# Down projection by token halves, three of four feature chunks by seven block products

**Trace summary.** The page is one execution under the profiler, slowest core; times in us unless marked ns, Lnnn a source line. Parts: engine busy times, 40 slices in busy tenths (PEclk is TensorE's granted clock), DMA queues, the critical chain, the costliest instruction groups (busy, mean ns, idle before and its releaser), DMA issues.

```text
span 1924.8 us, 33642 instructions; the slowest of 8 cores (1922.2 to 1924.8 us)
## 1 busy us (share of the span) xinstructions
PE 1886.2 (98%) x11872; PEld 1051.3 (55%) x11872; DVE 962.3 (50%) x1824; ACT 616.3 (32%) x893; POOL 258.5 (13%) x629
## 2 busy tenths in 40 slices
PE   6999999999999999999999999999999999999998
PEld 2688766666665444444444444444447644444467
DVE  0687644444446666666666666666635501103034
ACT  0111288888886122222222222222214300000003
POOL 2000133333332000000000000000001000000001
PEclk9999999999999999999999999999999999999999
DMA  9955623333325366666677666666668774646458
GB/s 151 165 90 88 111 64 88 79 78 78 79 58 97 60 103 106 103 103 102 108 110 110 105 104 102 107 108 106 106 88 192 152 140 88 153 86 153 88 146 270
DMA packets 92147, 212.98 MB, mean 111 GB/s; under 512 B 11920, under 2 KB 51856, under 8 KB 86032
## 3 DMA queue, kind: packets, MB, share of 16 engines
q0 software_dynamic: 34704, 148.55, 45.0%
q1 hardware_dynamic: 57280, 62.27, 14.5%
HBM read 301.12 MB, written 30.93 MB: 173 GB/s over the span
## 4 chain that ended last, share of the span: by engine, by line
PE 95%; DMA 2%; DVE 1%; issue 1%; ACT 1%; POOL 0%; DVEq 0%; SPq 0%; ACTq 0%; POOLq 0%
PE PS L522 95%; DMA AR<-xkv 2%; DMA AR<-wmt 1%; ACT AR L1458 0%; POOL AR L1541 0%; DVE AR L1161 0%; DVE AR L1100 0%; DVE mv L1131 0%; DVE stat L1176 0%; DVE AR L934 0%; ACT AR L1532 0%; DVE rcp L1154 0%; POOL AR L1614 0%; DVE AR L1106 0%; DVE AR L1124 0%
## 5 line engine op out<-in xcount | busy, mean ns | idle before, releaser
L522 PE MATMUL PS<-AR 128*128 128x512 bf16 (+3 forms) x11216 | 1824.8, 321 | 26.3 <-DMA AR<-WkT 15.9
L522 PEld LDWEIGHTS PS<-AR 128*128 128x128 bf16 x11216 | 995.0, 98 | 834.3 <-issue 53.1
L1458 ACT ACTIVATE AR<-PS,negc 128x1024 bf16<-128x1024 f32 (+7 forms) x384 | 323.2, 865 | 90.1 <-PE PS L522 76.5
L1321 DVE TENSOR_TENSOR a_b<-PS,AR 128x512 f32<-128x512 f32 (+1 forms) x16 | 9.5, 621 | 283.0 <-PE PS L522 272.8
L1614 POOL TENSOR_TENSOR AR<-AR,maskb 128x128 bf16<-128x128 bf16 x256 | 112.2, 439 | 189.8 <-ACT AR L1458 167.6
L1253 DVE TENSOR_TENSOR AR<-AR,PS 128x512 f32<-128x512 f32 x58 | 39.9, 687 | 157.1 <-PE PS L522 157.1
L1525 ACT ACT_TABLE_LOAD x1 | 1.3, 1283 | 348.8 <-DVE mv L1385 348.8
L1488 ACT COPY AR<-PS 128x512 f32<-128x512 f32 x58 | 33.7, 580 | 227.4 <-PE PS L522 227.4
L1470 ACT CAST a_b<-PS 128x512 bf16<-128x512 f32 x116 | 62.2, 589 | 88.6 <-PE PS L522 88.6
L1583 POOL DMA_DIRECT2D AR<-WupT x58 | 30.6, 531 | 336.9 <-PE PS L522 336.5
L1583 POOL DMA_DIRECT2D AR<-WgateT x58 | 30.6, 532 | 319.4 <-PE PS L522 305.3
(11 more groups left out here) (128 smaller groups left out, 1067.7 us busy)
## 6 DMA issues: line engine op xcount, KB each, us to landing
AR<-WupT POOLq DMA_DIRECT2D x64, 512.0 KB, 6.7
AR<-WgateT POOLq DMA_DIRECT2D x64, 512.0 KB, 8.5
AR<-WdownP POOLq DMA_DIRECT2D x32, 1024.0 KB, 11.2
AR<-xkv POOLq DMA_DIRECT2D x6, 2048.0 KB, 18.6
AR<-WqT POOLq DMA_DIRECT2D x16, 512.0 KB, 5.8
AR<-xtok SPq DMA_DIRECT2D x16, 512.0 KB, 3.7
scr_h<-AR SPq DMA_DIRECT2D x32, 256.0 KB, 2.4
out<-AR SPq DMA_DIRECT2D x16, 512.0 KB, 5.4
```

The lines of the kernel that those rows point to most:

```text
L522: return nc.tensor.matmul(o, lhsT, rhs, start=start, stop=stop, skip_group_check=True)
L1458: a.activation(ebuf[:, :, cs:], sps[:, :, cs:], AF.Exp, bias=negc[:, 0:1], scale=INV_SQRT_D).then_inc(sem["exp"], 1)
```

**Starting point.**

| what | value |
|---|---|
| time, median of 3 | 1926.85 us (1926.14 to 1927.24) |
| the profiled execution, its span | 1924.8 us (cores 1922.2 to 1924.8 us) |
| TensorE busy | 1886.2 us, 98% |
| VectorE busy | 962.3 us, 50% |
| ScalarE busy | 616.3 us, 32% |
| DMA moved | 212.98 MB, mean 111 GB/s |
| HBM read, written | 301.12 MB, 30.93 MB |
| TensorE in the chain that ended last | 95% |
| load of a Wdown piece, 1024 KB, to landing | 11.2 us |

**Computes.**

```python
x = layernorm(x + attention(x))          # 2 x 4096 x 2048, 16 heads, 4 KV heads, causal
u = fwht(x * SU_ug) / 64
up, gate = u @ W_up.T * ws_up, u @ W_gate.T * ws_gate      # 8192 features each
d = fwht(silu(gate) * up * SU_dp) / 64   # Hadamard over 8192
y = d @ W_down.T * (Wscale_dp * 64)      # 8192 -> 2048
x = layernorm(x + y)
```

**Patch.** The 1024 tokens are done in two halves (p), each against four chunks of 512 features (c). In chunks 0 to 2 of a half, blocks of 256 tokens, half the 8192 inner features and 256 outputs are multiplied by seven products, each with its own PSUM bank, accumulated over 8 pieces. VectorE makes five weight sums for each piece and five token forms for each piece of a half; ScalarE and VectorE combine the seven banks at the end of a chunk. Chunk 3 of each half is plain. GpSimd has Wdown cast to bf16 in DRAM during attention and up and gate; both halves read it from there, through three buffers. The rows of the second half wait in DRAM and come into `bt[0]` during chunk 3 of the first half. Of the second stage, 24 matmuls run beside the last gate unit, the rest in the chunks. Tiles 0 to 3 are normalised and stored during chunks 1 and 2 of the second half.

```diff
+EARLY = 24
+P_ORDER = (4, 2, 5, 1, 7, 3, 6)
+BANK_OF = {4: 0, 2: 4, 5: 2, 1: 5, 7: 3, 3: 1, 6: 6}
+FORM_ORDER = (2, 5, 1, 7, 6)
+CHUNKS = [(p, c) for p in range(2) for c in range(4)]
...
+            def seven_chunk(q):
+                p, c = CHUNKS[q]
+                at = second_at(p) if c == 0 else {}
+                for g in range(8):
+                    n = 8 * q + g
+                    w, ws = wp[rotation(n) % 3], wps[sums_number(n) % 2]
+                    pe.wait_ge("wd_sums", 5 * (sums_number(n) + 1))
+                    for k, m in enumerate(P_ORDER):
+                        for x in at.get((g, k), []):
+                            second(x)
+                        if (q, g, k) == (0, 0, 2):
+                            pe.wait_ge(*second_done(EARLY - 1))
+                            first_stage(NU - 1, 7)
...
+                        if m in FORM_ORDER:
+                            pe.wait_ge("forms", 5 * (8 * p + g) + FORM_ORDER.index(m) + 1)
+                        if g == 0:
+                            product_bank(q, m)
+                        for tp in range(2):
+                            for j in range(4):
...
+                                inst = mm(bank(BANK_OF[m], 256 * tp, 256 * tp + 256), a_, b_,
+                                          g == 0 and tp == 0 and j == 0, g == 7 and j == 3)
...
+            def down_sums(n):
...
+                dv.wait_ge(f"wd{rotation(n) % 3}", 16 * (rotation(n) // 3 + 1))
+                if k >= 2:
+                    dv.wait_ge("down_mark", piece_end(piece_of_sums(k - 2)))
...
+                v.tensor_tensor(S[1], B11_, B22_, ALU.add).then_inc(sem["wd_sums"], 1)
+                v.tensor_tensor(S[6], B11_, B12_, ALU.add).then_inc(sem["wd_sums"], 1)
+                v.tensor_tensor(S[7], B21_, B22_, ALU.add).then_inc(sem["wd_sums"], 1)
+                v.tensor_tensor(B21_, B21_, B11_, ALU.subtract).then_inc(sem["wd_sums"], 1)
+                v.tensor_tensor(B12_, B12_, B22_, ALU.subtract).then_inc(sem["wd_sums"], 1)
...
+            forms(0, 0, (7, 6))
+            for q in range(7):
+                for g in range(8):
+                    if seven((n + 1) // 8) and n < 55:
+                        down_sums(n + 1)
+                    if (q, g) == (0, 0):
+                        first_out(NU - 1, 7)
+                    if q:
+                        rest(q - 1, g)
+                    if q == 0 and g < 7:
+                        forms(0, g + 1)
...
+                if seven(q):
+                    combine(q)
...
+            def cast(k):
+                g_.dma_start(scr_wd[k][:, :], WdownP[k][:, :]).then_inc(sem["cast"], 16)
...
+            for n in range(3, 56):
+                gp.wait_ge("down_mark", piece_end(n - 3))
+                wd_load(n)
+            for g in range(8):
+                gp.wait_ge("down_mark", piece_end(48 + g))
+                g_.dma_start(
+                    wlast.rearrange("p (s r) -> p s r", s=4)[:, :, g * 1024:(g + 1) * 1024],
+                    scr_wd[24 + g].rearrange("p (s r) -> p s r", s=4)).then_inc(
+                    sem[f"wd_last{g}"], 16)
```

More of the change, by code:

```diff
@@ L214 @@
 Q_ORDER = list(range(8, 16)) + list(range(8))
[L215 to L297, removed]
@@ new lines, with seven, chunk_marks, mark_base @@
+EARLY = 24
[3 more added lines that the diff above has]
+CHUNKS = [(p, c) for p in range(2) for c in range(4)]
+TILE_BANK = [[0, 2, 4, 7], [7, 0, 2, 4]]
+def seven(q):
+    return CHUNKS[q][1] < 3
+def chunk_marks(q):
+    return 14 if seven(q) else 11 if q == 3 else 4
+def mark_base(q):
+    return sum(chunk_marks(i) for i in range(q))
+def granule_end(q, g):
+    return mark_base(q) + g + 1 if g < 7 else mark_base(q + 1)
@@ new lines, in piece_end, with product_end, sevens_before, sums_number @@
+def piece_end(n):
+    return granule_end(n // 8, n % 8)
+def product_end(q, k):
+    return mark_base(q) + 8 + k
+def sevens_before(q):
+    return sum(seven(i) for i in range(q))
+def sums_number(n):
+    return 8 * sevens_before(n // 8) + n % 8
+def piece_of_sums(k):
+    q = [i for i in range(8) if seven(i)][k // 8]
+    return 8 * q + k % 8
+def scaled_before(q):
+    return sum(2 if seven(i) else 4 for i in range(q))
+def second_at(hf):
+    at = {}
+    if hf == 0:
+        slots = [(g, k) for g in range(8) for k in range(7)][3:]
+        for x in range(EARLY, 64):
+            at[slots[x - EARLY]] = [x]
+    else:
+        for x in range(48, 64):
+            at[(x - 48) // 6, (x - 48) % 6 + 1] = [64 + x]
+    return at
@@ L355, in build_nc @@
         insert(1 + k // 32, k % 32, ("t2", 1, j), 6 + j % 2)
-    for j in range(LAG2):
-        side_at[(NU - 1, 16 + 4 + 4 * j)] = [("early", j)]
+    for x in range(EARLY):
+        side_at.setdefault((NU - 1, 1 + 5 * x // 4), []).append(("early", x))
     masks, n_masks = [0] * NS, 0
@@ L496, in k_number, with bts, tile_of, on_dve @@
             return sum(kind == "K" for kind, _, _ in KV_UNITS[:u])
[L498 to L516, removed]
+        def bts(j, lo=0, hi=HT):
+            return bt[0][:, j * HT + lo: j * HT + hi]
+        def tile_of(x):
+            g, r = x % 64 // 8, x % 8
+            return 4 * g + r if r < 4 else 32 + 4 * g + r - 4
+        def on_dve(x):
+            return x < EARLY and x % 2 == 1
+        def second_done(x):
+            if on_dve(x):
+                return "st2_dve", sum(on_dve(y) for y in range(x + 1))
+            return "st2_act", sum(not on_dve(y) for y in range(x + 1))
+        def second_bank(x):
+            if x < EARLY:
+                return 5 + x % 3
+            if 64 <= x < 64 + 48:
+                return (5, 3, 1, 6)[x % 4]
+            return 7
+        def quarter(i, k, g):
+            return bt[0].rearrange("p (j t) -> p j t", t=HT)[
+                :, 32 * k + 4 * g:32 * k + 4 * g + 4, 256 * i:256 * i + 256]
+        def wquarter(w, k, l):
+            return w.rearrange("p (k j e) -> p k j e", k=2, e=512)[:, k, :, 256 * l:256 * l + 256]
         def pe_program():
@@ L741, in beside @@
                     if p[0] == "early":
-                        early(p[1])
+                        second(p[1])
                     else:
@@ L872, in sum_free @@
[L872 to L879, removed]
-                elif c == 1:
-                    t0 = 2 * (0, 2, 1, 3)[t - 4]
-                    pe.wait_ge("scaled", max(down.out_at[t0], down.out_at[t0 + 1]) + 1)
-                elif c < 4 or t < 4:
-                    pe.wait_ge("scaled", down.out_at[NT * (c - 1) + t] + 1)
-                else:
-                    pe.wait_ge("scaled", len(down.out_at) + t - 3)
@@ new lines, in plain_mm, with plain_chunk_by_piece, w @@
+            def plain_mm(p, t, g, i, w):
+                f = 4 * g + i if i < 4 else 32 + 4 * g + i - 4
+                return mm(bank(TILE_BANK[p][t]), bts(f, t * 128, (t + 1) * 128),
+                          w(g, i), g == 0 and i == 0, g == 7 and i == 7)
+            def plain_chunk_by_piece(q):
+                m_of = {0: 4, 2: 5, 4: 2}
+                for g in range(8):
+                    n = 8 * q + g
+                    pe.wait_ge(f"wd{rotation(n) % 3}", 16 * (rotation(n) // 3 + 1))
+                    def w(g, i):
+                        return wp[rotation(n) % 3][:, i * 512:(i + 1) * 512]
+                    for s_ in range(8):
+                        if g >= 2 and g < 8:
+                            second(64 + 8 * (g - 2) + s_)
+                        if g < 7:
+                            for t in range(4):
+                                if g == 0 and s_ == 0 and t < 3:
+                                    bank_free(m_of[TILE_BANK[0][t]], q - 1)
+                                inst = plain_mm(0, t, g, s_, w)
+                        else:
+                            for i in range(4 * (s_ % 2), 4 * (s_ % 2) + 4):
+                                inst = plain_mm(0, s_ // 2, g, i, w)
+                            if s_ % 2:
+                                inst.then_inc(sem["down_mark"], 1)
+                    if g < 7:
+                        inst.then_inc(sem["down_mark"], 1)
@@ new lines, in plain_chunk_by_tile, with w @@
+            def plain_chunk_by_tile(q):
+                m_of = {0: 4, 2: 5, 4: 2}
+                def w(g, i):
+                    o_ = (i // 2) * 32 * 256 + g * 1024 + (i % 2) * 512
+                    return wlast[:, o_:o_ + 512]
+                for t in range(4):
+                    if t:
+                        bank_free(m_of[TILE_BANK[1][t]], q - 1)
+                    for g in range(8):
+                        pe.wait_ge(f"wd_last{g}", 16)
+                        for i in range(8):
+                            inst = plain_mm(1, t, g, i, w)
+                    inst.then_inc(sem["down_mark"], 1)
@@ L922, in dve_program @@
+            for q in range(8):
+                if seven(q):
+                    seven_chunk(q)
+                elif q == 3:
+                    plain_chunk_by_piece(q)
+                else:
```

(215 more changed lines are left out.)

418 lines of the change are left out of this document (194 added, 224 removed).

**Estimate beforehand.** The prediction took TensorE to bound the kernel and summed 1927 - 38 (matmul time saved) + 19 (stalls, turn and longer tail) = 1908 us, range 1892 to 1929 us.

**After the run.** Run time went up by 2.1%.

The kernel takes 1968.47 us (median of 4, 1962.7 to 1972.85) against 1926.93 us before it (4 runs): ratio 1.0214, 95% interval 1.0202 to 1.0225. Where a time of an experiment is given with a ratio, it is that ratio times the time of before on the same chip; executions in which one die was slowed are left out of it.

The account below looks back on a forecast made before the run.

Parts of the forecast that it names:

- TensorE is the bound: Down projection: TensorE is busy for all of a 100 us stretch, 465 matmuls at full granted clock, so it bounds the kernel.
- The saving: Down projection: matmul time falls from about 444 to about 408 us; 35 us go, 41 if half width costs exactly half.
- VectorE's sums fit beside TensorE: Each piece: five weight sums take 3.4 us beside 6.1 us of matmuls; with first-chunk token sums 6.9 against some 7.5 us.
- The turn of the stage: Start of the down projection: TensorE waits for the last first-stage output behind two groups of VectorE sums, about 4 us.
- The sizes of the transfer stalls: Down projection chunks: 2 us for each ordinary one, 2 to 3 us more in three crowded ones, 5 us ahead of the last.
- The sum of the costs: Down projection: transfer stalls, the turn and a slightly longer tail together give back some 19 us.
- The casts lie where transfers have room: Stages ahead of the down projection: casting Wdown in DRAM falls where transfers have room; no cost was given.
- The strongest way to the other side: Down projection: bf16 loads run at the casting rate, 203 GB/s, 447 us against 408 of matmuls; about 1950 us; slower 0.19.

**Why the prediction was wrong.**

It forecast 1908 us, 19 us faster; the kernel takes 1968 us, 42 us slower, outside its range of 1892 to 1929 us.

The main cause: the row traffic of each chunk (residual loads, row stores, 2 KB to a packet) comes in bursts beside the loads of Wdown, on the same transfer engines. A piece of Wdown then lands after 11 to 16 us, and three buffers and the 3.1 us of sums behind each landing allow about 9, so TensorE stands and then runs at a lower clock. Each part was taken away by itself. With the row traffic at an eighth of its bytes and all else whole the kernel took 1932 us; with the Wdown loads at an eighth 1919 us; with both and every other transfer of the stage at an eighth 1910 us; with all transfers whole and the weight sums left out 1946 us. Two places have their own form of it. In chunk 3 TensorE waits 14.6 us for the rows of the second half (14.9 without the sums), and 1.1 us with the row traffic at an eighth. In the last chunk the volume itself is too much: the engines are full from 1885 to 1917 us at 310 GB/s, and 8 to 14 us of that chunk's loss stay with the row traffic at an eighth.

- *TensorE is the bound.* Before the change: right. After it no longer in parts of the stage, where the chain of waits runs over landings.
- *The saving.* 444 us of matmuls fall to 408 us, 35 to 41 us saved: right. A piece of 56 half-width matmuls takes 6.115 us, 0.109 us each, and six such chunks and two plain ones 404 us without stalls.
- *VectorE's sums fit beside TensorE, as they are shorter than the matmuls of a piece.* Right as far as it goes: with all the stage's transfers at an eighth they cost TensorE waits of 2.2 us in all. It left out that the sums stand behind each landing and take 3.1 us off the time that the landing has: without them the kernel took 1946 us, 22 us less. It left out the statistics of four tiles too, for which VectorE waits for ScalarE four times ahead of a piece's sums; chunk 4 lost 7 us, 3.4 of them also with the transfers at an eighth.
- *The turn of the stage, about 4 us.* The step held for its mechanism, a wait of 3.5 us for the last first-stage output, and was too small. Another wait, 3.0 us for the row scatter, came with the second-stage matmuls that moved beside the last gate unit. Both were followed by a lower clock. The gate unit lost 6 us and chunk 0 about 11, and nearly all of it stays with every transfer of the stage at an eighth (3 to 5 and 11 to 12 us there, core by core).
- *The sizes of the transfer stalls: 2 us for each ordinary chunk, 2 to 3 more in crowded ones, 5 ahead of the last.* This is the step that failed. On the slowest core chunks 1 to 7 lost 5, 10, 16, 7, 5, 10 and 15 us, 69 us. The forecast divided 109 MB by 400 us, got 273 GB/s, and set it against 358 GB/s. The volume held up: 106.7 MB moved from 1460 us on. The mean hid two things. First, rows and pieces come together: in the worst burst the rows moved at 180 GB/s of engine time and the pieces at 359, and all 16 engines were taken. Second, a piece has one deadline of its own: it can be issued when the piece three back is done, and its 3.1 us of sums must end before the one ahead of it does. Two pieces of 6.1 us less the sums leave about 9 us from issue to landing. The kernel before had six buffers, each piece fed 13 us or more of matmuls, and its transfer engines were busy at a share of 0.61 from 1500 to 1900 us against 0.68 after the change; its pieces landed after 10.0 us and its row loads after 12.1 us (medians), which cost nothing.
- *The sum of the costs, some 19 us.* It does not follow from its own terms. 4 for the turn, 5 ahead of the last chunk, 2 for each of four ordinary chunks and 2 to 3 for each of three crowded ones are 23 to 26 us, and 29 to 32 us if those 2 to 3 come on top of 2 for each of the seven, as the words have it. That would have been about 1912 to 1921 us, still far from the measured time.
- *A price that was missing.* Waits were priced at their own length. Behind the wait of 3.0 us in the gate unit the 512-column matmuls start 0.43 us apart for 5.9 us, at 1.2 GHz, where 0.215 us is the rate at 2.4 GHz: 3 us more. Over the whole kernel the waits of TensorE in this stage were 54.8 us on the slowest core and 9.5 us with the transfers at an eighth, and its busy time for the same matmuls 1880.0 and 1859.2 us: 21 us of slower work on top of 45 us of waits.
- *The casts lie where transfers have room.* Nearly right. They delay the last gate units by up to 6.5 us on some cores and by nothing on others, and the slowest core sets the time. With all transfers of the stage at an eighth the ratio to before was 0.9915, and 0.9888 with the casts at an eighth as well; the intervals overlap, so their cost is not settled.
- *The strongest way to the other side, bf16 loads at the casting rate, 1950 us.* The direction came true and the mechanism did not: from 1500 to 1900 us the pieces moved at 341 GB/s of engine time, and not at 203.

The Trainium skill, "HBM Reference", section "Specifications (TRN2)", gives about 358 GB/s for each core when both cores of a pair stream. On the slowest core the trace agrees: its highest 10 us windows show 340 to 345 GB/s at a share of 1.01, with the other cores in the same stage. As a limit on each single window it does not hold: core 4 moved 387 GB/s from 1850 to 1860 us.

What stays open: why the row packets take up to twice as long per byte in a burst. The pieces beside them have a part in it. On the slowest core of the run with the Wdown loads at an eighth, the burst from 1538 to 1550 us reads

```profile
q1 hardware_dynamic: 1028, 1.89, 54.8%
```

which is 287 GB/s. Loads and stores of rows come together in every burst, on all cores at about the same time, and no run took these apart. No run changed the number of buffers either, so what more of them would give back is not shown. That 9 and not 18 us came back when the same row traffic was spread over four pieces shows that fewer rows at a time help only in part.

**What to carry to other kernels.**

Before work is moved from TensorE to transfers, price the transfers by engine time for each kind of packet, and set each load's landing in the worst burst against its own deadline, with the vector work behind the landing counted; a mean rate under the ceiling says nothing about either. A change that saves 8% of a stage's matmuls but halves the time for which a piece lasts, halves the number of buffers and puts vector work behind each landing spends the slack that made the stage run without waits, even where the transfer engines are hardly busier on average. And count a wait of some microseconds on TensorE at one and a half times to twice its length.

**What the runs showed of the hardware.**

- Row traffic beside pieces slows both. A load of 256 KB of rows landed after 12.1 us in the first burst of the full kernel, and after 5.4 us in the same burst with the Wdown loads at an eighth; a piece of 1 MB after 11.4 to 15.7 us in bursts, and after 5.1 us (median from 1530 to 1600 us, which holds two bursts) with the rows at an eighth.
- A load that casts from fp32 to bf16 takes more engine time than a load of the same bytes in bf16: the queue of the pieces moved 7.74 MB for 45.8% of 100 us before the change (169 GB/s, from 1600 to 1700 us) and 3.15 MB for 43.9% of 20 us after it (359 GB/s, from 1570 to 1590 us).
- Shares near 1 come with very different rates: 0.98 at 202 GB/s from 1540 to 1550 us, where rows and pieces mix, and 1.01 at 345 GB/s from 1880 to 1890 us. These are the two windows (columns as above):

```profile
1540.00:1550.00 10.00, 9.23 (x86) 8.07 (x84) 7.88 (x16) 0.00 (x0) 1.05 (x2) 1.00 0.98 202
...
1880.00:1890.00 10.00, 7.79 (x57) 6.30 (x58) 4.42 (x8) 3.29 (x5) 0.21 (x1) 0.83 1.01 345
```

- Short waits cost clock. The first of these windows begins at the end of the 3.0 us wait in the last gate unit and holds the slow matmuls behind it; the second shows the recovered clock:

```profile
1439.00:1446.00 7.00, 6.59 (x18) 2.35 (x19) 2.08 (x3) 2.15 (x4) 0.00 (x0) 0.55 0.30 122
1446.00:1454.00 8.00, 8.00 (x39) 3.63 (x38) 6.14 (x9) 4.70 (x9) 0.00 (x0) 1.00 0.07 16
```

  18 matmuls in 7 us at a granted clock of 0.55, 39 in 8 us at 1.00, with the same mix. The kernel before had a wait of 1.8 us at its turn and no 10 us stretch below 1.00 from 1436 to 1476 us. The Trainium skill, "TensorE: Matmul & The Clock Gate", section "What's actually happening", says that the throttled state is the default and activity releases it; the trace agrees.
- Eight cores that run one program drift apart when they lean on transfers: the spans of one execution were 1946.1 to 1971.8 us after the change, 1900.9 to 1909.2 us with all the stage's transfers at an eighth, 1900.0 to 1905.9 us with the casts at an eighth as well, and 1922.2 to 1924.8 us before the change.
